# A graph network and attention on eight cores: the loads of the later weights wait, under a new order of steps

**Trace summary.** The page is one execution under the profiler, slowest core; times in us unless marked ns, Lnnn a source line. Parts: engine busy times, 40 slices in busy tenths (PEclk is TensorE's granted clock), DMA queues, the critical chain, the costliest instruction groups (busy, mean ns, idle before and its releaser), DMA issues.

```text
span 205.5 us, 5159 instructions; the slowest of 8 cores (204.5 to 205.5 us)
## 1 busy us (share of the span) xinstructions
PE 187.5 (91%) x1784; PEld 143.1 (70%) x1784; DVE 163.6 (80%) x549; ACT 119.7 (58%) x362; POOL 86.9 (42%) x116
## 2 busy tenths in 40 slices
PE   5999999999999897979999999998999599799780
PEld 5988676887787585856877777866678367466550
DVE  0252989658749999979998996979999979779664
ACT  4444548594184224238988969841444399789620
POOL 3471050114256438360303680577457404555722
PEclk9999999999999999999999999999999979799999
DMA  6999961843010500300000000000200100000012
GB/s 161 225 286 285 257 228 45 220 133 93 6 29 0 127 3 2 100 16 3 3 0 3 3 0 3 0 3 0 77 5 37 43 2 3 2 3 0 0 71 85
DMA packets 6936, 13.17 MB, mean 64 GB/s; under 512 B 896, under 2 KB 5120, under 8 KB 6912
## 3 DMA queue, kind: packets, MB, share of 16 engines
q1 hardware_dynamic: 6912, 12.85, 21.9%
HBM read 11.28 MB, written 1.57 MB: 63 GB/s over the span
## 4 chain that ended last, share of the span: by engine, by line
PE 52%; DVE 30%; POOL 8%; issue 6%; ACT 2%; POOLq 0%; DVEq 0%; ACTq 0%
PE psum L430 36%; DVE minus_min L866 4%; PE psum L497 4%; PE psum L578 4%; POOL probs L980 3%; PE psum L538 2%; PE psum L549 2%; DVE z L839 2%; PE psum L438 2%; DVE scores_or_probsT L856 2%; DVE x L813 2%; DVE sidesT_lo L713 2%; DVE bn L770 2%; PE psum L563 2%; POOL root L948 2%
## 5 line engine op out<-in xcount | busy, mean ns | idle before, releaser
L430 PE MATMUL psum<-actT_hi,w_sides_hi 128*128 128x256 f16 x144 | 39.3, 273 | 0.3 <-DVE actT_lo L830 0.3
L430 PE MATMUL psum<-actT_lo,w_sides_hi 128*128 128x256 f16 x144 | 39.2, 273 | 0.0
L430 PE MATMUL psum<-actT_hi,w_sides_lo 128*128 128x256 f16 x144 | 39.2, 273 | 0.0
L666 ACT ACTIVATE probs<-scores_or_probsT,minus_max 128x128 f32<-128x128 f32 x96 | 37.2, 393 | 0.3 <-DVE minus_max L856 0.3
L980 POOL TENSOR_TENSOR probs<-probs,prob_scale 128x512 f32<-128x512 f32 x24 | 25.4, 1082 | 23.5 <-DVE prob_scale L888 23.5
L948 POOL TENSOR_TENSOR root<-moments,half_power 128x1 f32<-128x1 f32 x16 | 11.1, 696 | 54.4 <-DVE moments L777 54.3
L598 ACT ACTIVATE sidesT_hi<-psum 128x512 f16<-128x512 f32 x24 | 14.2, 594 | 21.0 <-PE psum L430 21.0
L856 DVE CUSTOM_DVE_ANT_0 scores_or_probsT<-psum,edge_bias 128x128 f32<-128x128 f32 x96 | 21.4, 282 | 4.0 <-PE psum L538 4.0
L598 ACT ACTIVATE scores_or_probsT<-psum 128x512 f32<-128x512 f32 x24 | 13.2, 591 | 13.7 <-PE psum L549 13.6
L713 DVE TENSOR_TENSOR sidesT_lo<-psum,sidesT_hi 128x512 f16<-128x512 f32 x24 | 16.2, 679 | 5.0 <-ACT sidesT_hi L598 4.9
L430 PE MATMUL psum<-x1T_hi,w_sides_hi 128*128 128x256 f16 x72 | 19.6, 273 | 0.1
(11 more groups left out here) (101 smaller groups left out, 497.6 us busy)
## 6 DMA issues: line engine op xcount, KB each, us to landing
probs<-weights_dram SPq DMA_DIRECT2D x8, 384.0 KB, 12.1
scores_or_probsT<-weights_dram SPq DMA_DIRECT2D x3, 576.0 KB, 8.8
input_or_hT<-xT_dram SPq DMA_DIRECT2D x8, 192.0 KB, 3.3
x_nat<-x_dram SPq DMA_DIRECT2D x8, 192.0 KB, 3.9
out_dram<-x SPq DMA_DIRECT2D x8, 192.0 KB, 1.9
adj_both<-adjs_dram SPq DMA_DIRECT2D x8, 128.0 KB, 5.4
row<-rows_dram SPq DMA_DIRECT2D x1, 960.0 KB, 13.9
qkT<-weights_dram SPq DMA_DIRECT2D x1, 576.0 KB, 5.6
```

Source lines behind the costliest of these rows:

```text
L430: last = pe.matmul(to, lhs(lh, t), rhs(rh, t), start=(t == 0 and k == 0), stop=(t == HC - 1 and k == 2))
L666: last = act.activation(probs[s][:, h, :], scores_or_probsT[s][:, h, :], ACT.Exp, bias=minus_max[s][:, h:h + 1], scale=-1.0, accum_out=row ...
```

**Timings so far.**

| | before |
|---|---|
| measured time, median of 2 runs | 207.19 us (207.17 to 207.21) |
| profiled execution, its own time | 207.33 us |
| its span, slowest core (all cores) | 205.5 us (204.5 to 205.5) |
| PE busy | 187.5 us, 91% |
| DVE busy | 163.6 us, 80% |
| ACT busy | 119.7 us, 58% |
| POOL busy | 86.9 us, 42% |
| DMA packets | 12.85 MB on the main queue, 21.9% of 16 engines' span |
| granted TensorE clock, slowest core | 0.981 |

**Task.**

```python
# 64 graphs of 128 nodes, H = 384; adj is 0/1, symmetric, with ones on the diagonal
def gnn(h, adj):                                  # two layers
    for l in range(2):
        m_left, m_right = h @ W_left[l].T, h @ W_right[l].T
        u_left, u_right = h @ m_left.T / sqrt(H), h @ m_right.T / sqrt(H)
        u = u_left * triu(adj) + u_right * triu(adj, 1).T
        e = exp(u) * adj
        att = e / (e.sum(-1) + 1e-10)
        ctx = att @ (h @ W_lin[l].T + b_lin[l])
        h = relu((ctx - mean) / (std(ddof=1) + 1e-3) * ln_a[l] + ln_b[l])
    return h
def attention(x, bias):                           # 12 heads of 32
    q, k, v = x @ Wq.T, x @ Wk.T, x @ Wv.T + bv   # split by heads
    a = softmax(q @ k.T * H**-0.5 + bias)         # rows that are all zero give zero
    return (a @ v) @ Wo.T + bo
x = layernorm(x + gnn(x, adj))
x = layernorm(x + attention(x, adj))
```

**Patch.** Two waits are put into the queue of DMA issues: the loads of parts 4 to 7 (layer 1) wait for the low half of part 3, and the loads of parts 8 to 12 (attention) wait for the first product of layer 1, m1_0 of graph 0. The whole TIMETABLE is replaced by another order of the same steps, with the same banks rule. At its head two inputs now come before part 0, parts 1 and 2 follow at once, and all three side products of graphs 0 and 1 stand before those of graphs 2 and 3. The warm-up, the instructions and the buffers stay the same. The timetable is cut here to its first twelve and last three lines on either side.

```diff
@@ TIMETABLE @@
-0:load_w0 1:load_xT 0:load_xT 0:load_w1 3:load_xT 2:load_xT 0:w_hi0 1:x_hi 0:x_hi 0:load_w2 1:x_lo 0:w_hi1 0:w_lo0
-0:x_lo 3:x_hi 0:load_lin0_rows 0:m0_0 0:load_adj 0:w_lo1 2:x_hi 0:w_hi2 3:x_lo 1:load_adj 0:m0_1 0:w_lo2 2:x_lo
-0:m_hi0_0 2:m0_0 0:load_w3 0:m0_2 0:masks 3:load_adj 0:m_lo0_0 0:m_hi0_1 0:m_lo0_1 0:load_w5 0:m_hi0_2 2:m0_1 1:masks
-0:m_lo0_2 0:edge_bias 0:w_hi3 0:u0 0:w_lo3 0:mask0 1:u0 0:side0 0:lin0 0:load_w7 0:load_rows 2:m_hi0_0 2:m_lo0_0 1:mask0
-1:side0 0:load_w4 3:masks 0:exp0 2:m_hi0_1 0:att0 1:lin0 2:m_lo0_1 0:w_hi5 1:exp0 0:w_hi7 0:lin_bias0 0:ctx0 2:load_adj
-2:m0_2 1:att0 2:m_hi0_2 1:lin_bias0 1:ctx0 0:bn_ctx0 0:aggr_ctx0 0:w_lo7 0:root_ctx0 0:spread0 0:scale0 0:shift_ctx0
-1:bn_ctx0 3:lin0 1:aggr_ctx0 0:load_x 0:load_w9 0:norm0 0:w_hi4 2:m_lo0_2 1:root_ctx0 0:load_w6 1:spread0 1:scale0
-1:shift_ctx0 0:zT 0:w_lo4 3:u0 2:masks 1:norm0 3:mask0 2:u0 3:side0 2:mask0 1:zT 2:side0 2:lin0 0:relu 0:load_w8
-3:lin_bias0 0:h_hi 3:exp0 1:relu 3:att0 2:exp0 0:load_w10 0:h_lo 1:h_hi 2:lin_bias0 4:load_xT 3:ctx0 1:h_lo 0:w_lo5
-0:lin1 3:bn_ctx0 2:att0 3:aggr_ctx0 3:root_ctx0 0:m1_0 0:w_hi6 0:m_hi1_0 3:spread0 0:m1_1 0:w_lo6 3:scale0 3:shift_ctx0
-3:norm0 5:load_xT 0:m_lo1_0 2:ctx0 0:w_hi10 3:zT 2:bn_ctx0 0:w_hi8 2:aggr_ctx0 2:root_ctx0 2:spread0 0:m_hi1_1 2:load_x
-3:relu 2:scale0 2:shift_ctx0 0:m1_2 0:m_hi1_2 2:norm0 0:m_lo1_1 1:lin1 0:load_w12 0:m_lo1_2 2:zT 3:h_hi 1:load_x 2:relu
 ...
-7:residual 7:pT1 6:p_copy2 5:bn_out 7:pT2 5:aggr_out 6:oT 5:var_out 7:p_copy0 4:aggr_out 7:p_copy1 4:var_out 7:p_copy2
-6:o_hi 5:root_out 6:o_lo 4:root_out 7:oT 6:y 7:o_hi 7:o_lo 5:result 4:result 6:add 6:bn_out 6:aggr_out 7:y 6:var_out
-4:store 7:add 5:store 7:bn_out 7:aggr_out 7:var_out 6:root_out 7:root_out 6:result 7:result 6:store 7:store
+1:load_xT 0:load_xT 0:load_w0 0:x_hi 0:load_w1 0:load_w2 1:x_hi 0:w_hi0 0:w_lo0 2:load_xT 0:w_hi1 0:w_hi2 0:w_lo1 1:x_lo
+0:x_lo 0:w_lo2 0:m0_0 0:m_hi0_0 3:load_xT 1:load_adj 0:m_lo0_0 2:x_hi 0:m0_1 2:x_lo 3:x_hi 0:load_w3 0:load_lin0_rows
+0:m_hi0_1 3:x_lo 0:m0_2 3:load_adj 1:masks 3:masks 0:m_hi0_2 0:load_adj 0:m_lo0_1 2:m0_0 0:w_hi3 0:m_lo0_2 1:u0 0:w_lo3
+0:u0 2:m_hi0_0 1:mask0 1:side0 1:lin0 1:exp0 0:masks 0:mask0 1:lin_bias0 2:load_adj 1:att0 0:side0 0:exp0 0:lin0 1:ctx0
+0:load_w5 1:bn_ctx0 0:load_w7 0:lin_bias0 2:m0_1 0:att0 2:m_lo0_0 1:aggr_ctx0 1:root_ctx0 0:ctx0 1:spread0 1:scale0
+1:shift_ctx0 0:w_hi7 2:m_hi0_1 0:bn_ctx0 2:m_lo0_1 2:masks 2:m0_2 3:lin0 0:w_lo7 0:aggr_ctx0 0:load_rows 1:norm0
+0:root_ctx0 2:m_hi0_2 2:m_lo0_2 0:spread0 0:w_hi5 0:load_w4 3:load_x 0:scale0 1:zT 3:lin_bias0 0:edge_bias 3:u0
+0:shift_ctx0 0:load_x 1:relu 2:u0 0:load_w6 3:mask0 0:norm0 2:lin0 3:side0 3:exp0 0:zT 2:mask0 2:side0 1:h_hi 3:att0
+0:w_hi4 1:h_lo 3:ctx0 0:w_lo4 2:lin_bias0 2:exp0 0:relu 2:att0 1:lin1 3:bn_ctx0 0:h_hi 0:h_lo 2:ctx0 3:aggr_ctx0 0:m1_0
+0:w_lo5 2:bn_ctx0 3:root_ctx0 3:spread0 2:edge_bias 2:aggr_ctx0 3:scale0 0:w_hi6 0:load_w12 0:m1_1 0:m_hi1_0
+3:shift_ctx0 4:load_xT 3:norm0 0:w_lo6 3:zT 3:relu 2:root_ctx0 2:spread0 0:m_hi1_1 1:lin_bias1 2:scale0 2:shift_ctx0
+1:load_x 3:h_hi 0:m_lo1_0 2:norm0 0:m1_2 3:h_lo 0:lin1 0:m_hi1_2 1:edge_bias 0:load_w8 2:zT 0:load_w9 0:m_lo1_1
 ...
+5:aggr_out 4:var_out 4:root_out 6:o_hi 5:var_out 7:pT1 6:o_lo 5:root_out 7:pT2 7:p_copy1 5:result 7:p_copy2 7:oT 7:o_hi
+4:result 5:store 7:o_lo 6:y 6:add 6:bn_out 6:aggr_out 7:y 7:add 6:var_out 6:root_out 7:bn_out 7:aggr_out 7:var_out
+7:root_out 6:result 4:store 7:result 6:store 7:store
@@ -386,6 +386,12 @@
                 sp.dma_start(adj_both[n % SETS][:, :, :], adjs[n]).then_inc(adj_loaded[n % SETS], 16)
 
             def load_weight(w):
+                if w in (*SIDES[1], FULL[1]):
+
+                    sp.wait_ge(weight_ready.sem, weight_ready.at(0, FULL[0]))
+                elif w > FULL[1]:
+
+                    sp.wait_ge(filled.sem, filled.at(0, M_STEPS[CHUNKS]))
                 sp.dma_start(stage[w], weights[:, part_columns[w]]).then_inc(weight_loaded[w], 16)
 
             def load_lin0_rows(_):
```

More of the change, by code:

```diff
@@ L50 @@
-3:norm0 5:load_xT 0:m_lo1_0 2:ctx0 0:w_hi10 3:zT 2:bn_ctx0 0:w_hi8 2:aggr_ctx0 2:root_ctx0 2:spread0 0:m_hi1_1 2:load_x
-3:relu 2:scale0 2:shift_ctx0 0:m1_2 0:m_hi1_2 2:norm0 0:m_lo1_1 1:lin1 0:load_w12 0:m_lo1_2 2:zT 3:h_hi 1:load_x 2:relu
-0:u1 3:h_lo 0:mask1 2:h_hi 1:u1 3:lin1 4:x_hi 1:mask1 2:h_lo 0:side1 2:m1_0 5:x_hi 1:side1 2:edge_bias 0:exp1 2:m1_1
-1:exp1 2:m_hi1_0 0:att1 0:lin_bias1 1:att1 0:w_lo8 0:load_w11 1:lin_bias1 7:load_xT 6:load_xT 2:m_hi1_1 0:ctx1
-4:load_adj 4:x_lo 0:bn_ctx1 1:ctx1 0:aggr_ctx1 1:bn_ctx1 2:lin1 5:x_lo 2:m1_2 1:aggr_ctx1 0:root_ctx1 0:spread1 0:scale1
@@ new lines @@
+0:w_hi4 1:h_lo 3:ctx0 0:w_lo4 2:lin_bias0 2:exp0 0:relu 2:att0 1:lin1 3:bn_ctx0 0:h_hi 0:h_lo 2:ctx0 3:aggr_ctx0 0:m1_0
+0:w_lo5 2:bn_ctx0 3:root_ctx0 3:spread0 2:edge_bias 2:aggr_ctx0 3:scale0 0:w_hi6 0:load_w12 0:m1_1 0:m_hi1_0
+3:shift_ctx0 4:load_xT 3:norm0 0:w_lo6 3:zT 3:relu 2:root_ctx0 2:spread0 0:m_hi1_1 1:lin_bias1 2:scale0 2:shift_ctx0
+1:load_x 3:h_hi 0:m_lo1_0 2:norm0 0:m1_2 3:h_lo 0:lin1 0:m_hi1_2 1:edge_bias 0:load_w8 2:zT 0:load_w9 0:m_lo1_1
+5:load_xT 0:m_lo1_2 1:u1 3:lin1 2:load_x 2:relu 1:mask1 2:h_hi 1:side1 2:h_lo 6:load_xT 0:u1 1:exp1 2:m1_0 1:att1
@@ new lines @@
+0:mask1 0:side1 1:ctx1 0:exp1 0:att1 0:lin_bias1 4:load_adj 0:ctx1 1:bn_ctx1 0:bn_ctx1 4:x_hi 1:aggr_ctx1 5:x_hi
+1:root_ctx1 1:spread1 2:m_hi1_0 0:w_hi12 1:scale1 0:w_hi9 0:aggr_ctx1 2:m1_1 0:w_lo9 5:load_adj 1:shift_ctx1 2:m1_2
+2:m_lo1_0 5:x_lo 0:w_hi8 2:m_hi1_1 5:masks 2:m_hi1_2 0:root_ctx1 2:m_lo1_1 2:m_lo1_2 3:lin_bias1 4:x_lo 2:lin1 7:load_xT
+0:spread1 0:scale1 0:w_lo12 3:u1 3:mask1 2:u1 3:side1 2:mask1 1:norm1 3:exp1 4:masks 3:edge_bias 0:shift_ctx1 4:m0_0
+1:gain 7:x_hi 0:norm1 4:m_hi0_0 3:att1 4:lin0 1:sum 0:gain 3:ctx1 4:m0_1 1:bn_sum 1:aggr_sum 1:var_sum 2:lin_bias1
@@ new lines @@
+6:x_hi 4:m_hi0_1 0:load_w10 4:m0_2 0:sum 0:bn_sum 4:m_lo0_0 3:bn_ctx1 3:aggr_ctx1 2:side1 5:lin0 1:root_sum 1:x1 6:x_lo
+2:exp1 1:xT 2:att1 4:m_lo0_1 4:m_hi0_2 3:root_ctx1 7:x_lo 0:w_hi10 0:aggr_sum 3:spread1 4:m_lo0_2 5:lin_bias0 7:load_adj
+5:u0 0:load_w11 4:u0 3:scale1 0:var_sum 0:w_lo10 3:shift_ctx1 3:norm1 2:ctx1 4:mask0 5:mask0 5:side0 0:root_sum 6:m0_0
+4:side0 6:load_adj 0:x1 0:w_lo8 7:masks 7:lin0 2:bn_ctx1 0:xT 1:xT_hi 5:exp0 5:att0 2:aggr_ctx1 5:ctx0 6:m_hi0_0 4:exp0
+4:att0 2:root_ctx1 1:xT_lo 0:xT_hi 6:m0_1 0:w_hi11 4:lin_bias0 6:m_hi0_1 2:spread1 0:xT_lo 4:ctx0 0:qk0 2:scale1
@@ new lines @@
+5:bn_ctx0 6:m_lo0_0 2:shift_ctx1 2:norm1 3:gain 5:aggr_ctx0 6:masks 3:sum 6:m0_2 2:gain 6:m_lo0_1 4:bn_ctx0 0:qk_hi0
+3:bn_sum 3:aggr_sum 0:qk_lo0 6:m_hi0_2 4:aggr_ctx0 3:var_sum 7:lin_bias0 5:root_ctx0 2:sum 2:bn_sum 0:qk1 3:root_sum
+6:m_lo0_2 5:spread0 3:x1 2:aggr_sum 2:var_sum 0:qk_hi1 4:root_ctx0 7:u0 3:xT 2:root_sum 0:qk_lo1 5:scale0 0:qk2 6:u0
+4:spread0 4:scale0 5:shift_ctx0 3:xT_hi 5:norm0 3:xT_lo 2:x1 0:w_lo11 2:xT 5:zT 4:shift_ctx0 0:qk_hi2 6:mask0 6:side0
+4:norm0 2:xT_hi 0:qk_lo2 7:mask0 5:relu 7:side0 6:lin0 2:xT_lo 6:exp0 6:att0 1:direct 4:zT 1:scores0 6:lin_bias0 2:qk0
@@ new lines @@
+2:residual 1:scores1 7:exp0 6:ctx0 4:relu 1:scores2 0:direct 6:bn_ctx0 0:v 1:probs0 6:aggr_ctx0 1:probs1 0:scores0
+5:h_hi 6:root_ctx0 6:spread0 0:scores1 2:qk1 7:att0 6:scale0 0:scores2 0:probs0 6:shift_ctx0 4:h_hi 0:probs1 4:h_lo
+1:min 7:ctx0 1:v 6:norm0 7:bn_ctx0 2:qk2 2:qk_hi0 7:aggr_ctx0 6:zT 0:residual 1:probs2 5:h_lo 0:probs2 4:m1_0 1:v_bias
+4:m1_1 2:qk_hi1 0:v_bias 2:qk_hi2 6:relu 4:m1_2 7:root_ctx0 0:min 6:h_hi 7:spread0 1:live 0:inverse 2:qk_lo0 2:qk_lo1
+2:qk_lo2 7:scale0 2:direct 1:inverse 7:shift_ctx0 4:m_hi1_0 4:m_hi1_1 1:prob_scale 0:live 7:norm0 4:m_hi1_2 5:edge_bias
@@ new lines @@
+4:load_x 4:m_lo1_0 7:zT 1:p_scale0 1:p_scale1 4:m_lo1_1 7:relu 4:m_lo1_2 2:scores0 2:probs0 5:u1 0:prob_scale 7:h_hi
+1:p_scale2 4:u1 6:h_lo 2:scores1 2:scores2 0:p_scale0 5:lin1 5:mask1 1:pT0 4:mask1 5:lin_bias1 7:h_lo 2:probs1 4:side1
+1:pT1 3:direct 3:scores0 5:side1 1:p_copy0 6:m1_0 4:exp1 3:residual 6:m1_1 2:probs2 4:lin1 1:p_copy1 6:m_hi1_0 3:scores1
+5:exp1 6:m_lo1_0 6:m1_2 5:att1 2:inverse 3:scores2 4:lin_bias1 3:probs0 3:probs1 4:att1 6:m_hi1_1 0:p_scale1 0:p_scale2
+0:pT0 1:pT2 4:ctx1 6:m_hi1_2 2:min 3:probs2 2:live 6:m_lo1_1 2:prob_scale 3:min 6:m_lo1_2 2:p_scale0 5:ctx1 1:p_copy2
@@ new lines @@
+6:lin1 5:load_x 1:oT 5:bn_ctx1 5:aggr_ctx1 0:p_copy0 1:o_hi 2:p_scale1 4:bn_ctx1 4:aggr_ctx1 3:live 4:edge_bias
+3:inverse 0:pT1 7:u1 1:residual 6:edge_bias 5:root_ctx1 0:pT2 1:o_lo 5:spread1 3:prob_scale 6:u1 4:root_ctx1 4:spread1
+4:scale1 5:scale1 1:y 0:p_copy1 6:lin_bias1 4:shift_ctx1 6:mask1 6:side1 2:pT0 3:p_scale0 3:p_scale1 1:add 0:p_copy2
+4:norm1 5:shift_ctx1 1:bn_out 0:oT 1:aggr_out 2:p_copy0 0:o_hi 2:pT1 2:p_copy1 4:gain 0:o_lo 4:sum 1:var_out 2:v
+2:v_bias 7:load_x 0:y 4:bn_sum 2:p_scale2 6:exp1 2:pT2 4:aggr_sum 1:root_out 3:pT0 3:pT1 5:norm1 1:result 6:att1 3:v
@@ new lines @@
```

(19 more changed lines are left out.)

**After the run.** Change in run time: -1.7%.

The changed kernel takes 204.29 us (median of 11 runs), the kernel before 207.25 us beside it (10 runs); the ratio is 0.9834, 95% interval 0.980 to 0.987: 1.7% faster. The changed kernel's times spread from 202.05 to 205.62 us, and so do its cores: in the profiled execution (204.94 us) core 4 needs 203.1 us and the other seven 198.8 to 200.5 us. Before, all eight lay within 1 us.

The account below looks back on a forecast made before the run. The prediction took TensorE to bound the kernel nearly from its start. From 207.2 us it summed 0 for the start, -0.5 for gates and middle and 0 for the end to about 206.7 us, range 203.4 to 210.3.

Parts of the forecast that it names:

- the first loads bound nothing: At the start: no weight holds TensorE, so clearing the DMA queues should move the start by less than 1 us either way.
- part 7 would land about when it did or somewhat later and cost nothing: First gate: part 7 lands about 23.47 us or somewhat later; its first user comes some ten microseconds behind.
- the way to a slower kernel that the prediction named: Late part 7 holds layer 0's evictions on ScalarE; TensorE lacks banks some 5 us, about 212 us; over 2% slower 0.14.
- The middle: Gates and middle together: 0.5 us gained; TensorE idles 0.77 us in 60 to 70 us, where VectorE is busy 9.44 of 10.
- The end: Last graphs: same staggered attention and closing chain, so 0 us, with no more than about 3 us either way.
- the 11.4 us of idle time: TensorE's idle time, mostly from 160 us to the end, of which the new order can win or lose a part.

**Why the prediction held its range and missed where the time went.**

The main cause of the outcome is the new order of steps, not the waits before the loads. With the new order and no waits the kernel took 203.23 us, with the order and the waits 204.29 us, with neither 207.3 us, and with the waits on the old order 220.47 us.

Two terms are used below. An ordinary core is one whose clock stays full until its last product. TensorE's loss is the time since 10 us, less the products done by then at their undisturbed pace (170.5 us in all).

- **That the first loads bound nothing: right.** The first product started at 9.85 us before and at 10.4 us after, and no weight was waited for at the start. Clearing the queues for the first parts took nothing off the path.
- **That part 7 would land about when it did or somewhat later and cost nothing: wrong in the cost.** The gate did open earlier (the low half of part 3 ended at 19.57 instead of 21.15 us), but the load took another 8.24 us on the slowest core: its high half began at 28.23 us, not at 23.47, after ScalarE had stood for 4.9 us; on the other cores it began at 24.7 to 27.1 us. The first user of part 7, layer 1's linear product, was not held, as predicted. What was held was ScalarE and through it the evictions: TensorE lost 1.45 us from 30 to 35 us on the slowest core. This is the way to a slower kernel that the prediction named, at 5 us. The waits cost 0.7 to 1.1 us in all (204.29 against 203.23 us without them). On the old order they cost 13 us, mostly by another way: the load of part 6 stood in the queue behind the gated load of part 9, and ScalarE waited 10.3 us for it, against 2.2 us for part 7.
- **The middle, put at half a microsecond together with the gates: mis-sized.** TensorE's idle time from 60 to 90 us went from 2.4 us (0.77 + 1.05 + 0.60) to none, and an ordinary core gained 2.9 us between 50 and 90 us, the largest part of its 5.4 us. The prediction counted the 0.77 us from 60 to 70 us alone, left out the 1.65 us behind them, and took VectorE's 9.44 busy us of 10 as they stood. It was in part waiting: from 60 to 90 us, 4.3 us of its busy time were instructions held at 1.6 to 3.6 times their length while GpSimd executed (284 ns of mask product taking 1.02 us), and before them it stood idle for 2.1 us for GpSimd's gain step. The new order leaves 0.4 to 1.1 us of the stretch in that window, and from 50 to 90 us 1.6 to 2.3 us of 4.3, so the stretch that is gone is not shown to be all of the gain. With GpSimd's gain step narrowed to one column, the old order took 201.48 us and the new 200.84 us, so that 4.1 us between the orders shrank to 0.6 us; the shorter chain of the gain itself is in that number too. TensorE's loss between 50 and 90 us in the old order went from 3.0 to 0.2 us with it. So GpSimd's gain step is shown to be what the old order lost its middle by; how much through the stretch and how much through the wait for it stays open. Moving three products of the old order into TensorE's gaps alone gave nothing (207.9 to 208.1 us), nor did moving two splits of the new order into the busy stretch take much away (203.49 us).
- **The end, put at zero within 3 us: inside its bound, but the gain was not foreseen.** Behind 150 us an ordinary core lost 10.4 us of TensorE's time before (19.1 in all, less 8.7 by then) and loses 9.1 us now (13.7 less 4.6), a gain of 1.3 us. Of the 11.4 us of idle time that the prediction counted there, 5.8 us lay behind TensorE's last product (200.2 us on the core that it read), where no order of products could fill them. The gain did not come by itself: the new end on the old beginning took 209.37 us, the new beginning with the old end 205.33 us, both with more of TensorE's time at half speed than in the new order.
- **What the metric shows of it.** In the profiled executions seven cores ended 4.7 to 6.0 us earlier than before, core 4 only 1.9 us, and that one sets the time. Its part 7 came latest (2.0 us behind an ordinary core at 50 us), and its clock fell while it still had products to do (below).

The forecast of 206.7 us was too high by 2.4 us; its range, 203.4 to 210.3 us, held the time. That it did is in part luck: the order alone, at 203.23 us, came out just below the range, and the cost of the waits, which the sum had at nothing, brought the time back into it.

**What to carry to other kernels.**

An engine that is 94% busy in a stretch may in part be held rather than loaded: compare single instructions with the shortest of their form, and look at what GpSimd executes beside the long ones, before trusting the busy share. In a kernel whose engines all work in order, give a load's wait a place in the order only where its landing has been counted from the moment the wait opens. Count also what stands behind that load in the queue. Filling gaps of the bound engine alone only moved them here, as the engine that it waits for got no further.

**What the runs showed of the hardware beyond what was expected.**

The gain in the metric is smaller than on an ordinary core partly because TensorE's clock falls on some cores only. In the new order without waits, core 2 and core 1 run nearly alike (0.4 us apart at 150 us) up to TensorE's wait of 2.0 us for the scaled probabilities of graph 6, which ends at 182.0 and 181.6 us. Then core 2:

```profile
180.00:190.00 10.00, 8.00 (x82) 5.54 (x82) 7.30 (x24) 7.28 (x26) 6.07 (x6) 0.83 0.00 0
```

and core 1:

```profile
180.00:190.00 10.00, 7.73 (x90) 5.51 (x90) 8.18 (x28) 8.34 (x27) 7.13 (x8) 1.00 0.01 2
```

Core 2 is granted 0.83 over these 10 us, which is half of full speed (1.2 instead of 2.4 GHz) for about 3.4 us ((1 - 0.83) / 0.5 x 10). Nine matmuls of its next full product take 2.06 us where they take 1.46 us a little later, and its span is 201.3 us against 199.5 us. The same fall is on core 4 of the kernel after, behind the same wait (0.88 from 180 us on, where an ordinary core's clock falls only behind its last product). It is there in most timings: of the eleven of the kernel after, only the fastest, 202.05 us, has no core below a mean of 0.994, and in each of the others the slowest core has 0.986 to 0.990. In the kernel before, core 0 was granted 0.91 from 160 to 180 us and core 1 full speed, and their spans are 205.2 and 205.1 us: there the fall cost nothing that the span shows.
